# A modelled order for the start of an eight-core attention and feed-forward layer

### What is the reference?

```python
...
    def _L0_attn_ref(u, Wq, bq, Wk, bk, Wv, bv, convq_w, convq_b, convk_w, convk_b, ssm_kernel, D_skip, Wo, bo):
...
        q = jnp.einsum('blh,eh->ble', u, Wq) + bq
        k = jnp.einsum('blh,eh->ble', u, Wk) + bk
        v = jnp.einsum('blh,eh->ble', u, Wv) + bv
...
        q = _dwconv(q, convq_w, convq_b)
        k = _dwconv(k, convk_w, convk_b)
        kv = k * v
        kv_f = jnp.fft.rfft(kv, n=fft_size)
        kernel_f = jnp.fft.rfft(ssm_kernel, n=fft_size)
        y = jnp.fft.irfft(kv_f * kernel_f, n=fft_size)[..., :Lq]
        y = (y + kv * D_skip[None, :, None]) * q
        y = jnp.transpose(y, (0, 2, 1))
        return jnp.einsum('blh,eh->ble', y, Wo) + bo
...
        h = jnp.einsum('bsd,fd->bsf', x, W1)
        a = _lookup_act(h)
        return jnp.einsum('bsf,df->bsd', a, W2)
...
    x = L0_attn_u
    xn = _layernorm(x, axis=-1)
    x = x + _L0_attn_ref(xn, ...) + _L0_ffn_ref(xn, L0_ffn_W1, L0_ffn_W2)
    return x
```

### What does the change do?

The hand-made rule for the start (interleave the pieces when their token tiles are there) is replaced by beginning(), a greedy simulation of TensorE, VectorE and ScalarE at build time. It takes fixed times of arrival for tokens and weights and fixed durations, starts whatever can start first, and its start times become the positions in the list. The pieces of the first three feature tiles get new borders, which end with whole token tiles: a stretch of 1024 is cut 256, 384, 384 for K and V alike (V had two pieces of 512). The square root becomes an item of its own (SQ), the refill of a token buffer another (LX), and LS now holds all four parts of a tile's statistics; before, the first part of the next tile stood in front of the normalising of the current one. The filter buffer moves: in "b" and "c" it now overlaps the first of the four token buffers, and its first load waits for the last use of that buffer, not for the last token tile; in "a" it overlaps none of them and its first load waits for nothing. The diff leaves out parts that only keep the simulation's books.

```diff
@@ -70,6 +70,11 @@
             self.kseg[0] = [(0, 352), (352, 480), (832, 450)]
             self.vseg[0] = [(0, 384), (384, 448), (832, 448)]
 
+        cut = {1280: (256, 256, 384, 384), 1024: (256, 384, 384), 896: (384, 512)}
+        at = {n: [sum(c[:i]) for i in range(len(c))] for n, c in cut.items()}
+        self.vlead = [list(zip(at[n], cut[n])) for n in stretches]
+        self.klead = [[(a + 2, w) if a else (0, w + 2) for a, w in v] for v in self.vlead]
         self.nb = [-(-n // BLK) for n in stretches]
         self.boff = [sum(self.nb[:t]) for t in range(self.ns)]
         self.nblk = sum(self.nb)
...
-                     h=512 * self.ntap + 256, hf=512 * self.ntap,
                      prod=768 * max(n * nt for _, n, nt, _ in self.pairs), z=1024 * self.nown,
                      qt=6 * own)
+        filt = dict(h=512 * self.ntap + 256, hf=512 * self.ntap)
+        sizes = {**filt, **sizes} if early_slots else {**sizes, **filt}
         self.o_b = O_CONST - sum(sizes.values())
         at = self.o_b
...
+        self.before_h = 0
+        if self.o["h"] < O_LN + LN_BYTES:
+            assert self.o["h"] + filt["h"] <= O_LN + 8192
+            self.before_h = (self.ntile - 1) // 4 * 4 + 1
...
+    def kpieces(self, e, t):
+        return self.klead[t] if e < LEAD else self.kseg[t]
+    def vpieces(self, e, t):
+        return self.vlead[t] if e < LEAD else self.vseg[t]
...
+def beginning(q):
...
+    x_at = [3.3, 10.1, 11.5, 16.5, 23.0, 30.4, 36.6, 43.2, 48.4, 54.8, 60.8]
+    w_at = [22.0, 28.5, 35.0, 41.5, 49.5, 57.5]
...
+    left = [("K", e, t, s) for (e, t), c in kseg.items() for s in range(len(c))]
+    left += [("V", e, t, s) for (e, t), c in vseg.items() for s in range(len(c))]
...
+    def ready(it):
+        kind, e, t, s = it
+        segs = kseg[e, t] if kind == "K" else vseg[e, t]
+        a, n = segs[s]
+        tile = tiles_for(q.first[t] + a + n + (2 if kind == "V" else 0)) - 1
+        if s and (kind, e, t, s - 1) not in done:
+            return never, ()
+        if kind == "V" and s == len(segs) - 1 and ("K", e, t, len(kseg[e, t]) - 1) not in done:
+            return never, ()
+        at = max(done.get(("XA", tile), never), weight((kind, e)))
+        tau = q.third(e, t)
+        if tau >= 3:
+            at = max(at, done.get(("KVD", tau - 3), never))
+        if len(jobs) >= 4:
+            at = max(at, done.get(("EV", jobs[-4]), never))
+        return at, (1, t, e, s, kind)
+    while left or kv < LEAD * q.ns or evict:
+        best = []
+        if lt < q.ntile:
+            at = done.get(("LN", lt), never)
+            if lt >= 2:
+                at = max(at, done.get(("XA", lt - 2), never))
+            best.append((max(clock["PE"], at), 0, (0,), "PE", ("LT", lt)))
+        for it in left:
+            at, rank = ready(it)
+            best.append((max(clock["PE"], at), 0, rank, "PE", it))
+        for i in range(ln, ls):
+            if ("SQ", i) not in done:
+                best.append((max(clock["ACT"], done["LS", i]), 1, (0,), "ACT", ("SQ", i)))
+                break
+        if evict:
+            it, at = evict[0]
+            best.append((max(clock["ACT"], at), 1, (1,), "ACT", it))
+        if ln < q.ntile:
+            at = done.get(("SQ", ln), never)
+            if ln >= 3:
+                at = max(at, done.get(("LT", ln - 3), never))
+            best.append((max(clock["DVE"], at), 2, (0,), "DVE", ("LN", ln)))
+        if ls < min(q.ntile, ln + 2):
+            best.append((max(clock["DVE"], arrival(ls)), 2, (2,), "DVE", ("LS", ls)))
+        if kv < LEAD * q.ns:
+            e, t = kv % LEAD, kv // LEAD
+            at = done.get(("EV", ("V", e, t, len(vseg[e, t]) - 1)), never)
+            if kv >= 2:
+                at = max(at, done.get(("KVD", kv - 2), never) + 10)
+            best.append((max(clock["DVE"], at), 2, (1,), "DVE", ("KV", e, t)))
+        at, _, _, engine, it = min(best)
+        assert at < never
...
+            if kind == "LT":
+                end = at + (1.06 if at > 30 else 1.86)
+                lt += 1
+            else:
+                w = it[:2]
+                if w not in first_use:
+                    first_use.append(w)
+                n = (kseg if kind == "K" else vseg)[it[1], it[2]][it[3]][1]
+                end = at + 16 * (n / 2400 + 0.0025)
+                left.remove(it)
+                jobs.append(it)
...
+            if kind == "LS":
+                end = at + 3.45
+                ls += 1
+            elif kind == "LN":
+                end = at + 1.35
+                keys["LX", it[1]] = end
+                ln += 1
+            else:
+                end = at + 0.9 + 0.0033 * q.stretches[it[2]]
+                keys[("PMST",) + it[1:]] = end + 0.2
+                done["KVD", kv] = end
+                kv += 1
...
+    return sorted((at / UNIT, it) for it, at in keys.items()), clock["PE"] / UNIT
...
-    todo, fill = [], []
-    for t in range(q.ns):
-        segs = [(q.first[t] + a + n, "K", s) for s, (a, n) in enumerate(q.kseg[t])]
-        segs += [(q.first[t] + 2 + a + n, "V", s) for s, (a, n) in enumerate(q.vseg[t])]
-        for end, kind, s in sorted(segs):
-            for e in range(LEAD - 1):
-                todo.append((tiles_for(end), (kind, e, t, s)))
-            late = tiles_for(q.first[t] + q.stretches[t] + 2) if q.ns > 1 else tiles_for(end) + 2
-            fill.append((late, (kind, LEAD - 1, t, s)))
-    fill.sort(key=lambda f: f[0])
-    for i in range(AHEAD):
-        put(pos, "LS", i)
-        put(pos, "LN", i)
-    for i in range(q.ntile):
-        put(pos, "LT", i)
-        n = 0
-        if i == 3:
-            group(*todo.pop(0)[1])
-        while todo and todo[0][0] <= i and n < 2:
-            group(*todo.pop(0)[1])
-            n += 1
-        if fill and fill[0][0] <= i:
-            group(*fill.pop(0)[1])
-        if i + AHEAD < q.ntile:
-            put(pos, "LS", i + AHEAD)
-            put(pos, "LN", i + AHEAD)
-    for _, it in todo + fill:
-        group(*it)
+    start, pos = beginning(q)
+    free = {}
+    for at, it in start:
+        put(at, *it)
+        if it[0] == "PMST":
+            kv_end[it[1:]] = at
+        elif it[0] == "LX":
+            free[it[1] + 1] = at
     for e in range(LEAD, FT):
         for t in range(q.ns):
             for s in range(len(q.kseg[t])):
...
-        put(at - 60 * f, "HL", c)
+        put(at - 60 * f if c else min(at - 60 * f, free.get(q.before_h, 0) + 1), "HL", c)
...
-                        if c == 0:
-                            g.wait_ge(s_nx, q.ntile)
-                        else:
+                        if c:
                             g.wait_ge(s_hf, 3 * c)
+                        elif q.before_h:
...
-                    if it[0] == "LN":
+                    if it[0] == "LX":
...
-                    if kind == "LS":
+                    if kind == "SQ":
...
                         i = it[1]
                         k = i % 4
                         n = tile_cols(i)[1]
-                        if i == 0:
-                            statistics(0, 0)
-                        for d in range(1, 4):
+                        for d in range(4):
                             statistics(i, d)
                         v.wait_ge(s_st, 6 * i + 4)
                         v.bn_aggr(mv[k][0:n, 0:2], st6[k][0:n, :]).then_inc(s_st, 1)
...
                         i = it[1]
                         k = i % 4
                         n = tile_cols(i)[1]
-                        if i + 1 < q.ntile:
-                            statistics(i + 1, 0)
                         v.wait_ge(s_rs, i + 1)
                         if i >= 3:
```

More of the change, by code:

```diff
@@ L276, in tiles_for, with arrival, weight @@
     return 1 + -(-(col - 2) // P)
-AHEAD = 2
+UNIT = 16 * 32 / 2400
+def beginning(q):
+    x_at = [3.3, 10.1, 11.5, 16.5, 23.0, 30.4, 36.6, 43.2, 48.4, 54.8, 60.8]
+    w_at = [22.0, 28.5, 35.0, 41.5, 49.5, 57.5]
+    first_use = []
+    clock = dict(PE=0.0, ACT=0.0, DVE=0.0)
+    done = {}
+    act_order, keys = [], {}
+    jobs = []
+    evict = []
+    kseg = {(e, t): q.kpieces(e, t) for e in range(LEAD) for t in range(q.ns)}
+    vseg = {(e, t): q.vpieces(e, t) for e in range(LEAD) for t in range(q.ns)}
+    left = [("K", e, t, s) for (e, t), c in kseg.items() for s in range(len(c))]
+    left += [("V", e, t, s) for (e, t), c in vseg.items() for s in range(len(c))]
+    ls = ln = lt = kv = 0
+    never = 1e9
+    def arrival(i):
+        while len(x_at) <= i:
+            x_at.append(max(x_at[-1] + 4.2, done.get(("LN", len(x_at) - 4), never) + 8))
+        return x_at[i]
+    def weight(w):
+        if w in first_use:
+            return w_at[first_use.index(w)]
+        n = len(first_use)
+        if w[0] == "V" and ("K", w[1]) not in first_use:
+            return never
+        return w_at[n] if n < len(w_at) else never
+    def ready(it):
[46 more added lines that the diff above has]
+        assert at < never
+        kind = it[0]
+        if engine == "PE":
```

(54 more changed lines are left out.)

### What does the profiler show before the change?

The page is one execution under the profiler, slowest core; times in us unless marked ns, Lnnn a source line. Parts: engine busy times, 40 slices in busy tenths (PEclk is TensorE's granted clock), DMA queues, the critical chain, the costliest instruction groups (busy, mean ns, idle before and its releaser), DMA issues.

```text
span 1819.4 us, 27292 instructions; the slowest of 8 cores (1783.1 to 1819.4 us)
## 1 busy us (share of the span) xinstructions
PE 1761.1 (97%) x9344; PEld 902.4 (50%) x9344; DVE 1012.4 (56%) x1928; ACT 662.2 (36%) x1202; POOL 117.8 (6%) x228
## 2 busy tenths in 40 slices
PE   4889999999999999999899999999999999999998
PEld 2455455555555555555455555555544444444443
DVE  7665269888897888978798888622200200201101
ACT  3454455555555655555445554333310000000000
POOL 2000000000000000000000000000110000000100
PEclk9878799999999999999999999999999999999999
DMA  9641623344534433534565764545596675765842
GB/s 244 196 156 48 112 41 61 65 74 83 92 65 83 87 66 61 66 59 82 103 111 93 113 116 75 97 83 91 96 186 127 128 133 92 150 111 104 157 82 65
DMA packets 147460, 184.33 MB, mean 101 GB/s; under 512 B 105714, under 2 KB 109938, under 8 KB 144370
## 3 DMA queue, kind: packets, MB, share of 16 engines
q0 software_dynamic: 30240, 110.02, 36.2%
q1 hardware_dynamic: 117076, 72.48, 17.1%
HBM read 256.29 MB, written 23.59 MB: 154 GB/s over the span
## 4 chain that ended last, share of the span: by engine, by line
PE 90%; DVE 4%; issue 2%; DMA 2%; ACT 1%; DVEq 0%; SPq 0%; ACTq 0%
PE ps L774 57%; PE ps L861 21%; PE ps L874 5%; PE ps L819 2%; DMA lnx<-x_slab 2%; PE ps L808 1%; PE ps L833 1%; DVE stat L1028 1%; DVE lnn L1066 1%; PE ps L792 1%; DVE c_prod L1146 0%; ACT c_xnT L954 0%; DVE c_prod L1153 0%; DVE c_t L1078 0%; DVE c_t L1081 0%
## 5 line engine op out<-in xcount | busy, mean ns | idle before, releaser
L774 PE MATMUL ps<-c_xnT,c_w 128*128 128x448 bf16 (+5 forms) x4608 | 889.2, 351 | 0.0
L774 PEld LDWEIGHTS ps<-c_xnT,c_w 128*128 128x128 bf16 x4608 | 450.9, 98 | 410.7 <-issue 27.8
L774 PE MATMUL ps<-c_xnT,w 128*128 128x448 bf16 (+5 forms) x1536 | 302.2, 352 | 5.7 <-ACT c_xnT L954 5.7
L1200 DVE TENSOR_TENSOR c_ob<-ps,c_xb 128x512 f32<-128x512 f32 x28 | 19.3, 691 | 369.0 <-PE ps L874 369.0
L1153 DVE TENSOR_TENSOR c_prod<-c_prod 128x1024 bf16<-128x1024 bf16 (+2 forms) x576 | 223.9, 463 | 0.0
L774 PEld LDWEIGHTS ps<-c_xnT,w 128*128 128x128 bf16 x1536 | 151.2, 99 | 142.8 <-issue 8.3
L861 PE MATMUL ps<-c_w,c_xnT 128*128 128x512 bf16 x784 | 170.2, 379 | 0.0
L1146 DVE TENSOR_TENSOR c_prod<-c_xw,c_hx 128x2048 bf16<-128x2048 bf16 x128 | 150.6, 1219 | 0.0
L921 ACT ACTIVATE c_u<-ps,small 128x448 f32<-128x448 f32 x128 | 81.2, 636 | 160.1 <-PE ps L774 144.9
L897 ACT ACTIVATE c_t<-ps,small 128x350 bf16<-128x350 f32 (+4 forms) x128 | 84.3, 659 | 132.4 <-PE ps L774 130.1
L974 ACT ACTIVATE c_t<-ps,small 128x512 bf16<-128x512 f32 (+1 forms) x96 | 64.2, 669 | 187.3 <-PE ps L774 187.2
(11 more groups left out here) (83 smaller groups left out, 1278.8 us busy)
## 6 DMA issues: line engine op xcount, KB each, us to landing
c_w<-w POOLq DMA_DIRECT2D x105, 512.0 KB, 6.0
lnx<-x_slab SPq DMA_DIRECT2D x23, 1024.0 KB, 7.0
pm_sp<-c_pm SPq DMA_DIRECT2D x48, 256.0 KB, 2.8
w<-w POOLq DMA_DIRECT2D x23, 512.0 KB, 5.7
c_hb<-hl POOLq DMA_DIRECT2D x16, 544.0 KB, 10.6
c_xb<-x_slab SPq DMA_DIRECT2D x28, 256.0 KB, 4.0
c_w<-wo POOLq DMA_DIRECT2D x14, 512.0 KB, 5.0
out<-c_ob SPq DMA_DIRECT2D x28, 256.0 KB, 3.0
```

The lines of the kernel that those rows point to most:

```text
L774: mm = t.matmul(bank(j % 4)[:, :n], wt[:, P * k:P * (k + 1)], xnT[:, k, c0:c0 + n], start=(k == 0), stop=(k == 15))
```

### How long did it take before?

| | us |
|---|---|
| time, three runs | 1803.43, 1823.86, 1866.71 (median 1823.86) |
| the profiled execution's own time | 1820.93 |
| span of the profile (slowest core, 2) | 1819.4 |
| spans of cores 0 to 3 | 1803.3, 1783.1, 1819.4, 1816.4 |
| spans of cores 4 to 7 | 1804.1, 1791.1, 1807.0, 1800.7 |
| TensorE busy on core 2 | 1761.1 (97%) |
| VectorE busy on core 2 | 1012.4 (56%) |
| ScalarE busy on core 2 | 662.2 (36%) |

### What happened to the run time?

The edit cost 0.57% of the run time.

The changed kernel took 1828.24 us (median of 20 executions; 1825.49 us for the kernel before, measured beside it): 1.0057 times the time before, 95% interval 1.0032 to 1.0082, so 0.6% slower. Behind this small number stand two large ones of opposite sign. Six cores became faster; the two that run program "a" became slower and now set the time alone. Since single executions of this eight-core program lose clock on a die, the ratio above leaves those with a large loss out, and the spans in the table (medians) and of the experiments are those of dies whose clock was undisturbed. The spans of the kernel before are from 13 executions measured beside a later run.

What follows compares the result with a forecast made beforehand. The prediction took TensorE to bound the middle and end, untouched by the change, with VectorE nearly as full until about 160 us. The 18 us regained on "c" gave 1824 - 18 = 1806 us, range 1784 to 1830.

Steps and rivals of the forecast that it cites:

- the gain on "c": First 200 us of "c": matmuls already possible go first, so 55 to 60% of 31.4 us TensorE idle returns, 18 us.
- The danger that the prediction named: Start, strict list: early pieces block transposes; VectorE waits 0.6 us for the square root in 24 tiles, 14 us, giving 1838 us.
- the granted clock on "c": Start of "c": clock lower on cores 2 and 3 than on 6; no change counted, only a wider range.
- on 'a' about 10 us better, so all programs move down together: Cores 0 and 4, at 1803 us: earlier filter load and better filling gain about 10 us, so "a" falls too.
- the removed filter wait on "a": Start of "a": the earlier filter load takes away a 6.0 us wait, part of the about 10 us.

### Why was the prediction wrong?

**What was said, and what came.** The forecast was 1806 us, 1% faster, with all three programs moving down together. Measured: 0.6% slower, interval 0.3 to 0.8%. The range up to 1830 us held the 1828.24 us, but the direction missed.

**Right: the gain on "c".** Of 31.4 us of idle TensorE time between 20 and 200 us, 18 us were to come back. 18.5 us did, by the busy times of core 6 (148.6 to 167.2 of 180 us), and the cores of "c" (2, 3, 6 and 7) fell by 23.3 us. The danger that the prediction named, that VectorE would wait 0.6 us in each tile for the square root, came in its size (11.0 us in 20 tiles on core 2 by 120 us, 7.5 us in 17 before), but did not decide.

**Put at nothing: the granted clock on "c".** The prediction took its 18 us from 1824 us. In the profile of the kernel before, the slowest core was core 2 with 1819.4 us, at a granted clock of 0.80 from 60 to 120 us and 0.77 to 200 us. The changed kernel has 1.00 and 0.98 there on all four "c" cores, and core 2 took 1776.5 us, 42.9 us less. But the cores of "a" stood at 1803.8 us before. So 1806 us could only come out if "a" did not lose, however much "c" gained.

**Wrong: the step "on 'a' about 10 us better, so all programs move down together".** The cores of "a" (0 and 4) became 22.2 us slower and took over as the slowest, with the other six 50 us ahead of them. The gain on "c" became invisible. The prediction read the change as acting on the first 200 us and leaving the middle alone. But the list is one sequence of positions: the convolution schedule is placed by a fixed distance behind the k*v step of the first feature tile, the projections of later tiles follow the end of the start, and the new start changed the distance between the two by 15.6 units of position, 3.3 us of matmul.

**The main cause is that offset, shown in both directions.** With nothing but the convolution schedule of "a" moved back to its old place, 15.6 units earlier, the cores of "a" fell from 1826.0 to 1811.9 us and the kernel to 0.990 of the time before. With nothing but the same shift put into the kernel before, they rose from 1803.8 us to 1828 to 1836 us, and TensorE's idle time from 160 to 500 us rose from 4.8 to 22.6 us (20.5 us in the changed kernel). The traces show where. Followed weight load by weight load of TensorE, counted from the last, core 0 of the changed kernel was about level with the kernel before at 146 us, 21.5 us behind it at 457 us and 23.4 us at the end; with the schedule moved back it was 3.9, 7.5 and 6.8 us behind.

**How 3.3 us of offset cost so much.** Two items fell on the wrong side of their neighbours, again and again, until the drift between the two periods put them right. First, VectorE's k*v step came ahead of the output multiply, for which TensorE's next inverse waits. Secondly, filter loads came one weight load later in their queue, and that weight load waits for TensorE to finish with its slot (the filter load issued at 164.01 us below was issued at 155.26 us in the kernel before): in the timeline of core 0 of the changed kernel (start, length, engine, line; idle before in brackets) the weight load was issued at 163.49 us and the filter load behind it at 164.01, and VectorE, ready at 169.7, idled 4.97 us until 174.64.

```profile
163.49 0.53 POOL L789 DMA_DIRECT2D a_w<-wk  x1 [9.99 <-PE ps L914]
164.01 0.54 POOL L805 DMA_DIRECT2D a_hb<-hl  x1
...
174.64 0.22 DVE L1241 TENSOR_TENSOR a_hb<-a_hb 128x128 bf16<-128x128 bf16 x1 [4.97 <-DMA a_hb<-hl]
```

Moving only the k*v step behind the multiply took 5.1 us off, moving only the filter load ahead of the weight load 7.4 us, and both together 16.9 us. That is more than the sum of 12.5 us, though on few spans (three of 1804.3 to 1812.4 us for both together). Each alone left a wait: with k*v moved, VectorE's wait for the filter from 160 to 500 us grew from 22.4 to 31.4 us; with the filter load moved, TensorE still waited 10.6 us for the multiply, against 17.3 us. The Trainium skill states in "TensorE: Matmul & The Clock Gate", section "Architectural detail: the array is 16× 32×32, not 1× 128×128", that the queues of VectorE and ScalarE are strict FIFO. The trace agrees: on core 0 of the changed kernel one multiply ran at 195.03 us, 6.9 us after its inverse was done at 188.13, behind what stood ahead of it.

**Wrong in size: the removed filter wait on "a".** The prediction took away a 6.0 us wait of TensorE for the first filter. It did vanish, and the first piece of feature tile 3 started 6.8 us earlier (99.42 against 106.25 us on core 0). But the next wait stood close behind. The convolution also needs the transposed k*v of tile 0, and that step began no earlier (its fold was done at 90.8 us against 90.5); TensorE waited 4.0 us for it, and ran the next piece slowly. The timeline of TensorE on core 0 of the changed kernel:

```profile
99.42 2.55 PE L914 MATMUL ps<-a_xnT,a_w 128*128 128x352 bf16 x16
...
109.48 0.43 PE L959 MATMUL ps<-kvT,tab_sb 128*128 128x512 bf16 x2 [3.99 <-DMA kvT<-pm_sp]
109.84 4.88 PE L914 MATMUL ps<-a_xnT,a_w 128*128 128x450 bf16 x16
...
120.73 3.19 PE L914 MATMUL ps<-a_xnT,a_w 128*128 128x448 bf16 x16
```

At the last piece of tile 3 the lead was 0.9 us (120.73 against 121.63 us). Of the 10 us promised on "a", one was left there, and none by 146 us; this core ended 23.4 us later than in the kernel before.

**What stays open.** With the order of "a" undone and "b" and "c" changed, the cores of "a" took 1809.4 us, 5.6 us more than before. Some 3 us of that go with a filter load near 433 us that took 9.7 us to land instead of 7.4 us on core 0 (9.3 instead of 8.0 on core 4). What slowed it, transfers of the other cores at new times or the moved filter buffer, was not tried, and neither were the undivided statistics alone. Programs "b" and "c" had their convolution schedules moved by the same rule, by 35.7 and 20.5 units, and became faster all the same; why their interleaving bore it was not tried either.

### What carries over to other kernels?

In a list that merges several streams of work by position, an edit of the first phase also sets the offset between all later streams: compare the merged order of each engine behind the edit, for each program separately, before you price the edit by its own stretch. If an in-order engine or load queue serves two streams, look which items changed sides; a step of 4 us that comes ahead of one that the bottleneck waits for can cost more than the start gained. And where cores run different programs, a gain counts only up to the core that is next in line: here 23 us on four cores were worth nothing.

### What did the runs show of the hardware?

A short wait of TensorE cost more than its length. On core 0 of the changed kernel, after 3.99 us of waiting, 16 matmuls of 450 columns took 4.88 us, against 3.20 us for the same piece in the kernel before; the granted clock from 109 to 115 us was 0.72, a mean of its two levels, 1.2 and 2.4 GHz. In the kernel before, behind a wait of 5.97 us on the same core, 16 matmuls of 448 columns took 5.00 us, against 3.19 us for later ones of that size. Over 160 to 500 us the granted clock was 0.97 where TensorE idled 20.5 us and 1.00 where it idled 4.8 us. The Trainium skill describes this in "TensorE: Matmul & The Clock Gate", section "HAM oscillation — how this bites in real kernels": a matmul stream that waits for data between its tiles starts the next one at the lower clock. The trace agrees in kind, with 1.7 us lost behind a wait of 4.0 us.
